# Cross-attention on eight cores: the turned maxima in a PSUM bank of their own, narrow value matmuls into one bank, and another order of the maxima

### Which function is being tuned?

```python
q = rmsnorm(heads(layernorm(x) @ Wq.T + bq)); k = rmsnorm(heads(ctx @ Wk.T + bk)); v = heads(ctx @ Wv.T + bv)
attn = einsum('bhqd,bhkd->bhqk', q, k) * HEAD_DIM ** -0.5
attn = softmax(where(mask == 0, -inf, attn))
x = x + einsum('bhqk,bhkd->bhqd', attn, v) @ Wo.T + bo
x = x + ffn(layernorm(x))            # silu(gate) * up, then down
x = x + align(ctx, layernorm(x))     # dynamic time warping, walked back
x = x + experts(layernorm(x))        # top 2 of 8
```

### Which lines change?

The turned maxima get bank 7 for themselves. Both tiles of a half collect their value sums in bank 6: one matmul of zeros opens all 288 columns, and each chunk then adds only to the 18 or 27 columns of the two or three heads that its rows belong to. The product for the output bias moves from the end of `values_in` to a place ahead of it (`bias_out`, bank 1), and its addition on VectorE moves ahead of `values(0)`; VectorE's order of maxima and values, and TensorE's order of scores, turns, `keyed` and `values`, are changed. The filler matmul ahead of each score of tiles 1 to 3 is left out; four fillers are put in elsewhere. The first hunk, which adds the semaphore `bo_ps`, is left out here.

```diff
@@ -279,6 +279,7 @@
         FB = ((0, 1, 2), (3, 5, 4))
         ZB, DB = (2, 6), (7, 5)
         TB = (0, 1, 3)
+        OT_AT = (256, 256, 0, 256)
 
         def skewed(t, half_of, rows, shift, cols):
 
@@ -549,7 +550,7 @@
             def tops_out(t):
 
                 act.wait_ge(topT_ps, t + 1)
-                copy(QT[R1:RX, :, t * P:(t + 1) * P], PS[R1:RX, 3, :].rearrange("p (g t) -> p g t", g=NG)).then_inc(topT_sb, 1)
+                copy(QT[R1:RX, :, t * P:(t + 1) * P], PS[R1:RX, 7, :].rearrange("p (g t) -> p g t", g=NG)).then_inc(topT_sb, 1)
 
             def exps(h, i):
                 act.wait_ge(st_ps, NC // 2 * h + i + 1)
@@ -557,8 +558,8 @@
                                      ACT.Exp).then_inc(exp_ok, 1)
 
             def out_T(t):
-                act.wait_ge(oT_ps, t + 1)
-                copy(OT[:, t, :], PS[:, (0, 1, 6, 7)[t], 256:384]).then_inc(oT_sb, 1)
+                act.wait_ge(oT_ps, (1, 2, 4, 4)[t])
+                copy(OT[:, t, :], PS[:, (0, 1, 7, 7)[t], OT_AT[t]:OT_AT[t] + P]).then_inc(oT_sb, 1)
 
             tops_out(0)
             tops_out(1)
@@ -766,6 +767,8 @@
                                       PS[0:RX, 4, P:P + NG * KL].rearrange("p (g k) -> p g k", g=NG), HMG[0:RX, j:j + 1], None, ALU.mult)
             ins.then_inc(kb_ok, 1)
             remainders(0)
+            dve.wait_ge(bo_ps, 1)
+            V.tensor_tensor(BIASO[:, :], PS[:, 1, 384:512], BO, ALU.add).then_inc(bo_ok, 1)
             values(0)
             squares(1)
             queries(1)
@@ -782,7 +785,7 @@
 
             def normalised(t):
                 dve.wait_ge(pv_ps, t // half + 1)
-                O = PS[:, 6 + t % 2, 0:NH * VW].rearrange("p (h w) -> p h w", w=VW)
+                O = PS[:, 6, t % 2 * NH * VW:(t % 2 + 1) * NH * VW].rearrange("p (h w) -> p h w", w=VW)
                 step.link(V.reciprocal(rcp[:, t, :], O[:, :, HD]))
                 V.tensor_tensor(heads_of(ON[:, t, :]), O[:, :, 0:HD], bc(rcp[:, t, :].unsqueeze(2), [P, NH, HD]), ALU.mult).then_inc(on_ok, 1)
 
@@ -832,22 +835,21 @@
 
             for part in range(2):
                 largest(0, part)
+            for part in range(2):
+                largest(1, part)
             queries_out(3)
             values(1)
+            largest(2, 0)
+            values(2)
+            largest(2, 1)
+            for part in range(2):
+                largest(3, part)
 
             dve.wait_ge(ld_mask, 16)
             step.link(V.tensor_single_scalar(kept[:, :], mi[:, :], 0.0, ALU.not_equal))
             step.link(V.tensor_reduce(cnt[:, :], kept[:, :], AX, ALU.add))
             step.link(V.reciprocal(nanf[:, :], cnt[:, :]))
             step.link(V.tensor_scalar(nanf[:, :], nanf[:, :], 0.0, None, ALU.mult))
-            for part in range(2):
-                largest(1, part)
-            values(2)
-
-            V.tensor_tensor(BIASO[:, :], PS[:, 6, 384:512], BO, ALU.add).then_inc(bo_ok, 1)
-            for t in range(2, Q):
-                for part in range(2):
-                    largest(t, part)
 
             dve.wait_ge(ld_ctx, 16)
             step.link(V.tensor_tensor(CSQ[:, :], CKA, CKA, ALU.mult))
@@ -1107,11 +1109,11 @@
                 for c in range(n * CB_V, min((n + 1) * CB_V, NC)):
                     s = c * P % KL
                     ins = mm(PS[:, 6, (c - n * CB_V) * D:(c - n * CB_V + 1) * D], CT3[:, s:s + P], WV)
-                if c + 1 < NC:
-                    ins.then_inc(v_ps, 1)
-                else:
-                    pe.wait_ge(bvt_ok, 1)
-                    mm(PS[:, 6, 384:512], BVT[:, :], WO).then_inc(v_ps, 1)
+                ins.then_inc(v_ps, 1)
+
+            def bias_out():
+                pe.wait_ge(bvt_ok, 1)
+                mm(PS[:, 1, 384:512], BVT[:, :], WO).then_inc(bo_ps, 1)
 
             def keys_T():
                 pe.wait_ge(k3_ok, 1)
@@ -1120,6 +1122,7 @@
                 ins.then_inc(k3_ps, 1)
 
             keys_T()
+            bias_out()
             values_in(0)
             stir(7, 3)
             queries_T(0)
@@ -1138,16 +1141,18 @@
                     pe.wait_ge(qn_ok, 2)
                 if t:
                     pe.wait_ge(top_ok, 2 * (t - 1) + 1 + g // 2)
-                    if g == 3:
-                        pe.wait_ge(topT_sb, t)
-                if t:
-                    stir(g, 1)
+                if t == 0 and g == 1:
+                    pe.wait_ge(bo_ok, 1)
                 mm(PS[:, g, 0:GK], QT[0:R1 + 1, g, t * P:(t + 1) * P], KB[0:R1 + 1, g, KPAD:KPAD + GK]).then_inc(sc_ps, 1)
 
             def tops_T(t):
                 pe.wait_ge(top_ok, 2 * t + 2)
+                if t:
+                    pe.wait_ge(topT_sb, t)
+                else:
+                    pe.wait_ge(q3_sb[2], 1)
                 for g in range(NG):
-                    ins = nc.tensor.transpose(PS[0:RX, 3, g * P:(g + 1) * P], top[:, t % 2, g, :], ident[:, :])
+                    ins = nc.tensor.transpose(PS[0:RX, 7, g * P:(g + 1) * P], top[:, t % 2, g, :], ident[:, :])
                 ins.then_inc(topT_ps, 1)
 
             def keyed(h, i):
@@ -1168,22 +1173,24 @@
                 ins.then_inc(st_ps, 1)
 
             def values(h, i):
-                if i == 0 and h == 0:
-                    pe.wait_ge(vx_ok, 3)
-                    pe.wait_ge(bo_ok, 1)
-                if i == 0 and h == 1:
-                    pe.wait_ge(on_ok, half)
+                if i == 0:
+                    if h == 0:
+                        pe.wait_ge(vx_ok, 3)
+                    else:
+                        pe.wait_ge(on_ok, half)
+                    mm(PS[:, 6, 0:half * NH * VW], idle[:, 0:P], idle[:, 0:half * NH * VW], stop=False, skip_group_check=True)
                 pe.wait_ge(exp_ok, NC // 2 * h + i + 1)
                 for q in range(half):
                     for c in (2 * i, 2 * i + 1):
-                        ins = mm(PS[:, 6 + q, 0:NH * VW], PT[:, h, c, q * P:(q + 1) * P],
-                                 VX[:, c, :, :].rearrange("p h w -> p (h w)"), start=c == 0, stop=c == NC - 1)
+                        h0, h1 = c * P // KL, min((c * P + P - 1) // KL + 1, NH)
+                        ins = mm(PS[:, 6, (q * NH + h0) * VW:(q * NH + h1) * VW], PT[:, h, c, q * P:(q + 1) * P],
+                                 VX[:, c, h0:h1, :].rearrange("p h w -> p (h w)"), start=False, skip_group_check=True)
                 if i == NC // 2 - 1:
                     ins.then_inc(pv_ps, 1)
 
             def out_T(t):
                 pe.wait_ge(on_ok, t + 1)
-                nc.tensor.transpose(PS[:, (0, 1, 6, 7)[t], 256:384], ON[:, t, :], ident[:, :]).then_inc(oT_ps, 1)
+                nc.tensor.transpose(PS[:, (0, 1, 7, 7)[t], OT_AT[t]:OT_AT[t] + P], ON[:, t, :], ident[:, :]).then_inc(oT_ps, 1)
 
             def out_proj(t):
                 pe.wait_ge(oT_sb, t + 1)
@@ -1245,29 +1252,31 @@
                 scores(0, g)
             queries_T(2)
             queries_T(3)
-            for g in range(3):
+            for g in range(NG):
                 scores(1, g)
+            tops_T(0)
+            scores(2, 0)
+            scores(2, 1)
+            stir(4, 3)
+            scores(2, 2)
+            scores(2, 3)
+            tops_T(1)
+            stir(4, 1)
+            keyed(0, 0)
             values_in(2)
-            tops_T(0)
-            scores(1, 3)
-            for g in range(3):
-                scores(2, g)
-            tops_T(1)
-            keyed(0, 0)
-            scores(2, 3)
             keyed(0, 1)
             scores(3, 0)
             scores(3, 1)
             values(0, 0)
+            keyed(0, 2)
             tops_T(2)
             scores(3, 2)
             scores(3, 3)
-            keyed(0, 2)
             values(0, 1)
             keyed(0, 3)
             values(0, 2)
+            keyed(0, 4)
             tops_T(3)
-            keyed(0, 4)
             values(0, 3)
             keyed(1, 0)
             values(0, 4)
```

More of the change, by code:

```diff
@@ L242, in build @@
         (xn_ok, xT_ps, xT_sb, q_ps, qsq_ok, qn_ok, qhi_ok, q3_ok, q3_ps, q3_sb, k_ps, ksq_ok, kn_ok, khi_ok, k3_ok, k3_ps,
-         kb_zero, kb_ok, v_ps, vx_ok, bvt_ok, bo_ok, bo_add) = map(sem, (
+         kb_zero, kb_ok, v_ps, vx_ok, bvt_ok, bo_ps, bo_ok, bo_add) = map(sem, (
              "xn_ok", "xT_ps", "xT_sb", "q_ps", "qsq_ok", "qn_ok", "qhi_ok", "q3_ok", "q3_ps", "q3_sb", "k_ps", "ksq_ok",
-             "kn_ok", "khi_ok", "k3_ok", "k3_ps", "kb_zero", "kb_ok", "v_ps", "vx_ok", "bvt_ok", "bo_ok", "bo_add"))
+             "kn_ok", "khi_ok", "k3_ok", "k3_ps", "kb_zero", "kb_ok", "v_ps", "vx_ok", "bvt_ok", "bo_ps", "bo_ok", "bo_add"))
         (sc_ps, top_ok, topT_ps, topT_sb, st_ps, exp_ok, pv_ps, on_ok, oT_ps, oT_sb, wo_ps, x1_ok) = map(sem, (
```

### Where does the old version spend its time?

One profiled execution on the slowest core, in us unless ns is written; L12 is line 12 of the kernel. 1 busy time (PEld: TensorE's weight loads), 2 busy tenths in 40 slices (PEclk: granted clock), 3 DMA queues, 4 the chain that ended last, 5 costly groups with the idle time before them and its releaser, 6 DMA issues.

```text
span 183.8 us, 2923 instructions; the slowest of 8 cores (181.4 to 183.8 us)
## 1 busy us (share of the span) xinstructions
PE 114.4 (62%) x932; PEld 89.9 (49%) x932; DVE 120.4 (65%) x460; ACT 72.0 (39%) x172; POOL 75.6 (41%) x167
## 2 busy tenths in 40 slices
PE   6989878979887794222232355553123336899993
PEld 2556747869764573222232245542011123389992
DVE  1576875213475378999999999975764444487553
ACT  3124532354523656766676666653000000132220
POOL 7730009970217217655666556669950000200000
PEclk9999999999999999555555555555555555699999
DMA  4888980000000001500000000000000000000000
GB/s 78 113 214 182 285 313 36 0 0 4 2 0 0 2 12 48 136 2 4 0 0 0 5 0 0 0 2 5 0 0 0 0 0 0 0 0 4 0 4 29
DMA packets 2558, 6.79 MB, mean 37 GB/s; under 512 B 512, under 2 KB 1774, under 8 KB 2286
## 3 DMA queue, kind: packets, MB, share of 16 engines
q1 hardware_dynamic: 2396, 6.34, 13.5%
q10 hardware_dynamic: 146, 0.27, 0.8%
HBM read 5.39 MB, written 1.21 MB: 36 GB/s over the span
## 4 chain that ended last, share of the span: by engine, by line
DVE 40%; PE 33%; issue 13%; ACT 6%; DMA 5%; SPq 1%; POOL 1%; POOLq 0%; DVEq 0%; ACTq 0%
PE PS L1046 30%; DVE PT L885 9%; DVE hit L943 9%; DVE MM L901 5%; DMA SM<-in_small_dram 5%; DVE WS L916 3%; DVE WS L906 2%; ACT QT L483 1%; DVE top L781 1%; PE PS L1150 1%; DVE bst L681 1%; DVE VX L730 1%; DVE XN L688 1%; DVE KB L765 1%; ACT PT L612 1%
## 5 line engine op out<-in xcount | busy, mean ns | idle before, releaser
L1046 PE MATMUL PS<-ident,PT 32*64 32x20 f32 x216 | 16.2, 266 | 23.2 <-DVE PT L885 23.2
L1046 PEld LDWEIGHTS PS<-ident,PT 32*64 32x64 f32 x216 | 14.3, 206 | 24.7 <-DVE WS L906 24.6
L1046 PE MATMUL PS<-idle 128*128 128x512 bf16 x53 | 20.8, 491 | 3.6 <-POOL idle L338 1.5
L943 DVE SCALAR_TENSOR_TENSOR hit<-JH,PS,FT 128x16 f32<-128x16 f32 x39 | 15.1, 388 | 11.8 <-PE PS L1046 11.8
L885 DVE TENSOR_TENSOR_SCAN PT<-SQ,PT,QN 64x64 f32<-64x64 f32 x52 | 21.8, 422 | 0.6 <-ACT SQ L635 0.5
L1046 PE MATMUL PS<-hs,blk 128*128 128x1 f16 x39 | 7.2, 186 | 19.3 <-DVE hit L943 19.3
L458 POOL TENSOR_TENSOR QN<-WS 64x128 f32<-64x128 f32 x27 | 10.6, 392 | 19.7 <-DVE WS L906 19.7
L906 DVE TENSOR_TENSOR_SCAN WS<-MM,WS,DP 64x64 f32<-64x64 f32 x44 | 16.6, 378 | 1.5
L412 POOL TENSOR_SCALAR std<-mv 128x2 f32<-128x2 f32 x5 | 1.2, 232 | 37.9 <-DVE mv L684 37.9
L483 ACT ACTIVATE XNT<-PS 128x256 f32<-128x256 f32 x5 | 1.9, 375 | 36.3 <-PE PS L1398 34.2
L630 ACT ACTIVATE QN<-QN,tiny 64x128 f32<-64x128 f32 x27 | 10.8, 401 | 11.6 <-POOL QN L458 11.6
(11 more groups left out here) (252 smaller groups left out, 307.3 us busy)
## 6 DMA issues: line engine op xcount, KB each, us to landing
MW<-in_moe_dram SPq DMA_DIRECT2D x1, 2048.0 KB, 14.0
MW<-in_moe_dram SPq DMA_DIRECT2D x1, 1028.0 KB, 15.7
cost_skewed<-bigs SPq DMA_DIRECT2D x2, 448.0 KB, 4.9
wi<-in_ffn_dram SPq DMA_DIRECT2D x1, 576.0 KB, 9.2
DP<-cost_skewed SPq DMA_DIRECT2D x1, 416.0 KB, 4.8
AW<-in_attn_dram ACTq DMA_DIRECT2D x1, 258.0 KB, 5.1
X<-in_x_dram SPq DMA_DIRECT2D x2, 128.0 KB, 4.1
CX<-in_ctx_dram SPq DMA_DIRECT2D x1, 243.5 KB, 5.7
```

The lines of the kernel that those rows point to most:

```text
L943: V.scalar_tensor_tensor(hit[:, :, :], JH[:, :, :], came, bc(FT[:, i // RW:i // RW + NB, i % RW, i // RW].unsqueeze(2), [P, NB, 2]), ALU.i ...
L1046: return nc.tensor.matmul(o, l, r, start=start, stop=stop, **kw)
```

### How fast was the old version?

| | |
|---|---|
| time, median of 3 runs | 185.15 us (184.79 to 185.78) |
| the profiled execution's own time | 185.56 us |
| its span on the slowest core | 183.8 us (cores 181.4 to 183.8) |
| busy: PE, PEld, DVE, ACT, POOL | 114.4, 89.9, 120.4, 72.0, 75.6 us |
| PE records of `VX` by `PT`, 144 columns | 80, 11.6 us busy |

### Did it help?

The kernel now needs 3.4% more time.

The changed kernel takes 191.35 us (median of 4 runs, 190.97 to 192.84) beside 185.4 us for the kernel before (4 runs, 184.79 to 185.78): a ratio of 1.0343, 95% interval 1.0304 to 1.0382. It is 3.4% slower. The spans of its cores are 187.6 to 189.5 us, against 181.4 to 183.8 us. In some executions of a kernel the cores of one die run at a lower clock and it takes longer: the ratios here leave these executions out, the medians count them.

The account below looks back on a forecast made before the run. Between about 16 and 50 us it took TensorE at full clock, in turn with single ScalarE and VectorE links, as the bound; -2.5 - 0.8 + 0.3 + 0.2 = -2.8 us took 185.15 to 182.4 us, range 180.6 to 184.5.

Parts of the forecast that it names:

- A value step of 0.65 us: Attention, TensorE: eight records of a value step, 1.15 us before, shrink to an estimated 0.65 us with only weight loads left.
- The largest term: Value steps before the residual at 44.85 us: five of seven taken as on the chain, 0.5 us each, 2.5 us saved.
- The clock as the way to the other side: Twelve fillers gone, TensorE less busy between 22 and 45 us, clock falls in feed-forward: near 187 us; slower overall 0.09.
- The bank of their own and the closer maxima: Tile 1 scores skip a 0.77 us wait for bank 3, fillers ahead of scores go, VectorE maxima follow closer: 0.8 us saved.
- what the sum called secondary: The second saving, 0.8 us, from the bank 3 wait, the fillers ahead of scores and closer maxima on VectorE.
- The small costs: Attention: output bias addition moved ahead adds 0.3 us, one opening matmul on the chain 0.2 us, turned maxima perhaps some tenths.
- some tenths for the turned maxima: Tile 2's turned maxima sit ahead of a ScalarE exponential while TensorE does more before turning them: may cost some tenths.
- What follows simply starts earlier: After the residual at 44.85 us, feed-forward, costs, path and experts are a chain that should start earlier, by 2.8 us.

### Why was the prediction wrong?

It forecast 182.4 us (180.6 to 184.5) and a gain of 2.8 us; the kernel took 191.35 us, 3.4% more than before.

**The main cause.** The value matmuls write 18 or 27 columns in place of 144. TensorE then spends a value step on loading weights (0.99 us of loads beside 0.97 us of matmul records), and its granted clock falls from 1.00 to 0.50 at 28 to 36 us and stays low to 56 to 60 us, on all eight cores. With the 144-column matmuls put back, and nothing else, the changed kernel took 183.7 us and kept its clock; with the narrow matmuls kept and a matmul of zeros after each it took 183.96 us and kept it too. With the narrow matmuls as the only change, the kernel before went to 192.76 us. So the width costs 7.65 us, and costs it through the clock: with the clock kept, narrow with the zeros and wide come out within 0.3 us of each other. The Trainium skill, "TensorE: Matmul & The Clock Gate", section on the clock gate, says that the default state is the slow one and that activity releases it. The trace agrees in its two levels, 0.50 and 1.00; here the clock fell after a window in which PE was busy 4.02 us of 5, and stayed at 1.00 with the wide matmuls and 3.26 us of 5, so the busy time of the records didn't tell the two apart.

**A value step of 0.65 us: missed.** A value step is four value matmuls, each with new weights, in eight records. The largest term said that five steps on the chain would shrink from 1.15 to 0.65 us, 2.5 us in all; the 0.65 was an estimate from "narrow records of the page elsewhere", for which no row was given. At the full clock the records of a step took 0.97 us, and its weight loads are 0.99 us long. The prediction had read the 1.04 us of weight loads of before as overlapped, and so as nearly free. They were the floor here, and taking columns away from under them stopped paying when they were reached. Even the 0.18 us between 1.15 and 0.97 is too much, as the records overlap: the group after a step started 0.81 us after the step's first matmul, and 0.89 us in the kernel before. That makes 0.08 us a step, and about 0.4 us for the term. The Trainium skill, same page, section "LDWEIGHTS (loading the stationary operand)", says that a load's time goes by the columns of the stationary operand; its formula gives an estimate of 107 ns for 128, or 0.85 us for eight. At the full clock the trace is near that, with eight loads in 0.99 us and the step over in 0.81; at the low clock the eight took 1.82 us and the step 1.56, and there the measurement decides.

**The clock as the way to the other side: named, with the wrong trigger, time and place.** The prediction gave as the strongest risk that the missing fillers would cool TensorE, in the feed-forward layer, for 187 us. With the fillers ahead of the scores put back, the changed kernel still took 192.67 us, its clock fell on all eight cores at 32 to 40 us, and the fall came in the attention itself, before any work of the feed-forward layer. What failed is the step that counted the narrow matmuls as pure gain, with nothing for the clock, and looked for lost activity only among the fillers. The chance of 0.09 for slower was too low for a change that takes most of the streamed columns out of a stretch whose speed rests on the clock.

**The bank of their own and the closer maxima: right in kind, too small.** The prediction gave 0.8 us to the turned maxima's own bank, the scores' fillers that go and the closer maxima. The last maxima started 4.33 us earlier (3.75 us if the earlier start of the stretch is taken off), and with wide value matmuls put back the rest of the change (order, banks, dropped fillers) gained 1.0% (ratio 0.9900), some 1.9 us. With the fillers put back too the gain was 0.28%, some 0.5 us. So what the sum called secondary is all the gain that was measured, and most of it comes from leaving out fillers that the new order no longer needs.

**The small costs: about as forecast.** The prediction put 0.3 us for the addition of the output bias ahead of the first values, 0.2 us for the matmul of zeros that opens a half, and some tenths for the turned maxima. The addition took 0.28 us at 17.13 us. The opening matmul has a record of 0.30 us, but the first value matmul starts 0.13 us after it. The turned maxima of tile 2 do stand ahead of an exponential, and TensorE waited for one there (1.02 us at 30.50 us), a wait that the kernel with wide value matmuls has too.

**What follows simply starts earlier: wrong for the feed-forward layer, right behind it.** From the first residual to the first feed-forward sum the kernel took 13.36 us in place of 9.33, since the clock was still low; with wide value matmuls, and the clock kept, the same stretch took 9.29 us. From the first step of the path to the end it took 113.8 us in place of 114.0.

### What carries over to other kernels?

Before making matmuls narrower, look at the weight load beside them: if it already fills the step, only a little is to be won, and the columns that go may have been what kept the clock up. Put a price on the clock for every stretch that loses streamed columns, however busy its records look. Where weight loads set the pace, a filler between them may cost next to nothing (0.03 us each here). The twelve fillers ahead of the scores cost 0.7% in the new order, some 1.3 us or 0.11 us each, so after a reordering test whether a filler is still wanted.

### What did the runs show that was not expected?

- Useless zeros made a kernel 7.4 us faster: 191.35 us without, 183.96 us with 38 of them, at 0.03 us each in a value step.
- PE's busy time was the same, 4.59 us of 5 with 36 records, in a window where the clock later held (wide) and in one where it fell soon after (narrow). With wide matmuls in the new order the clock held at 3.26 us of 5.
- The weight loads slow down with the clock: the eight of a value step took 0.99 us at 1.00 and 1.82 us at 0.50, and the step was over in 0.81 and in 1.56 us.
- Fillers did different things in two orders of the same work: left out of the old one they cost 0.9%, left out of the new one they gained 0.7%.
